# The first feed-forward dealt out over the first attention's passes

**Profiler page.** How to read it: one execution, slowest core, us unless ns; L and a number is a source line. 1 busy time by engine, 2 the same in 40 slices (tenths; PEclk the granted TensorE clock), 3 DMA queues, 4 the chain that set the end, 5 groups by cost and what they waited for, 6 DMA issues and landing times.

```text
span 1168.9 us, 17599 instructions
## 1 busy us (share of the span) xinstructions
PE 965.7 (83%) x5750; PEld 602.6 (52%) x5794; DVE 904.3 (77%) x1787; ACT 638.8 (55%) x1027; POOL 146.6 (13%) x267
## 2 busy tenths in 40 slices
PE   2776787778777786699689789999999999999765
PEld 1544233333333333344577567777777777777433
DVE  5967899999999999575345267878887887788597
ACT  0568677777777777444111155555555555555533
POOL 5420000000000000022100000101001010110022
PEclk8878556565556557699699899999999999999978
DMA  4400799999999999910000300000000000000000
GB/s 144 158 1 1 131 193 186 181 190 185 181 189 185 181 190 185 224 44 0 1 1 1 108 1 1 1 1 1 1 1 1 1 2 1 1 1 1 1 10 28
DMA packets 277659, 85.05 MB, mean 73 GB/s; under 512 B 266848, under 2 KB 274272, under 8 KB 277344
## 3 DMA queue, kind: packets, MB, share of 16 engines
q1 hardware_dynamic: 273712, 78.40, 34.1%
q10 hardware_dynamic: 3888, 5.91, 1.5%
HBM read 16.14 MB, written 1.05 MB: 15 GB/s over the span
## 4 chain that ended last, share of the span: by engine, by line
PE 47%; issue 37%; DVE 6%; POOL 5%; ACT 3%; DMA 1%; POOLq 1%; ACTq 0%; DVEq 0%; SPq 0%
PE PS L674 10%; PE PS L653 9%; PE PS L663 5%; PE PS L630 5%; PE PS L685 5%; PE PS L575 3%; POOL arena L288 2%; PE PS L584 2%; PE PS L641 2%; PE PS L519 1%; PE PS L525 1%; DMA arena<-in_x 1%; ACT arena L788 1%; PE PS L562 1%; POOL arena L297 1%
## 5 line engine op out<-in xcount | busy, mean ns | idle before, releaser
L1127 DVE TENSOR_SCALAR_CACHE_REDUCE arena<-PS,arena 128x1024 f32<-128x1024 f32 x256 | 334.0, 1313 | 18.5 <-PE PS L456 7.9
L855 ACT ACTIVATE arena<-arena 128x2048 int16<-128x2048 f32 x128 | 256.3, 2002 | 95.9 <-POOL arena L288 95.9
L456 PE MATMUL PS<-arena 128*128 128x512 bf16 x472 | 230.2, 579 | 83.5 <-DVE arena L1127 69.6
L938 ACT ACTIVATE arena<-arena 128x512 f32<-128x512 f32 x128 | 92.4, 722 | 171.4 <-DVE arena L1298 171.4
L653 PE MATMUL PS<-arena 128*128 128x512 f32 x256 | 131.9, 597 | 0.0
L456 PEld LDWEIGHTS PS<-arena 128*128 (+1 forms) x512 | 32.9, 108 | 187.2 <-DVE arena L1127 158.1
L674 PE MATMUL PS<-arena 128*128 128x256 f32 x512 | 127.2, 391 | 1.3 <-ACT arena L948 1.3
L476 PEld LDWEIGHTS PS<-arena 128*128 128x128 f16 x2048 | 82.3, 107 | 69.0 <-issue 57.0
L674 PEld LDWEIGHTS PS<-arena 128*128 128x128 f32 x512 | 92.3, 189 | 31.5 <-ACT arena L948 21.4
L1295 DVE SCALAR_TENSOR_TENSOR arena<-PS,arena 128x512 f32<-128x512 f32 x128 | 95.8, 748 | 1.5 <-POOL arena L323 0.8
L323 POOL TENSOR_TENSOR arena<-arena 128x2 f32<-128x2 f32 x64 | 44.6, 698 | 377.5 <-DVE arena L1282 377.5
(11 more groups left out here) (171 smaller groups left out, 1300.9 us busy)
## 6 DMA issues: line engine op xcount, KB each, us to landing
arena<-in_ctxT SPq DMA_DIRECT2D x4, 512.0 KB, 11.1
arena<-arena SPq DMA_TRANSPOSE x128, 4.5
arena<-in_Wq SPq DMA_DIRECT2D x1, 2048.0 KB, 7.6
arena<-in_Wo SPq DMA_DIRECT2D x1, 2048.0 KB, 13.0
arena<-in_x ACTq DMA_DIRECT2D x1, 1024.0 KB, 10.3
arena<-in_Wg SPq DMA_DIRECT2D x1, 1024.0 KB, 5.8
arena<-in_Wu SPq DMA_DIRECT2D x1, 1024.0 KB, 8.3
arena<-in_Wd SPq DMA_DIRECT2D x1, 1024.0 KB, 10.2
```

The source lines that it names most:

```text
L456: last = nc.tensor.matmul(bank(2 * half + n), QT[:, bass.ds(u, 1), :].rearrange("p a b -> p (a b)"), kT[:, (h % H0) // 2, half * 1024 + n ...
L855: nc.scalar.activation(e16[:, h % 4, :], nS[:, h % 2, :], ACT.Exp, bias=nb1[:, h % 2:h % 2 + 1], scale=-1.0, accum_out=sA[:, bass.ds(u, 1) ...
L938: nc.scalar.activation(sE[:, j % 2, :], sS[:, j % 2, :], ACT.Exp, bias=st[:, 260 + j % 4:261 + j % 4], accum_out=st[:, 264 + j % 4:265 + j ...
L1127: V.tensor_scalar(nS[:, h % 2, half * 1024:(half + 1) * 1024], PS[:, 2 * half:2 * half + 2, :].rearrange("p a b -> p (a b)"), nsq[:, bass. ...
```

**Timings so far.**

| what | value |
|---|---|
| device time, median of 3 runs | 1169.45 us (1168.93 to 1170.82) |
| the profiled execution | 1170.74 us, its span 1168.9 us |
| busy over the span: TensorE, VectorE, ScalarE, GpSimd | 965.7, 904.3, 638.8, 146.6 us |
| granted TensorE clock, mean of the span | 0.822 of full speed |
| attention 0 | about 133 to 487 us |
| keys and values of attention 1 | about 488 to 558 us |
| projection and feed-forward 0 | about 558 to 662 us |

**Computes.**

```python
x = x + jnp.tanh(g_xattn[0]) * _L0_xattn_ref(_layernorm(x), ctx_2048, ...)   # attention 0
x = x + jnp.tanh(g_ffn[0])   * _L0_ffn_ref(_layernorm(x), w1, w3, w2)        # feed-forward 0
x = x + jnp.tanh(g_xattn[1]) * _L1_xattn_ref(_layernorm(x), ctx_2048, ...)   # attention 1
x = x + jnp.tanh(g_ffn[1])   * _L1_ffn_ref(_layernorm(x), ...)               # feed-forward 1

# attention 0: 16 heads of 16, every row attends to all 2048 context rows
    attn = jnp.einsum('bhqd,bhkd->bhqk', q, k)          # q, k, v fake-quantized to 8 bits
    attn = jax.nn.softmax(attn.astype(jnp.float32), axis=-1)
    attn = _fq_unsigned(attn, axis=-1)
    out = jnp.einsum('bhqk,bhkd->bhqd', attn, v)
    ...
    return out @ Wp + bp

# feed-forward 0: w1, w3 [682, 256], w2 [256, 682], each rounded to -1, 0, 1 times its mean size
    h1 = jnp.einsum('bsd,hd->bsh', x, w1q)
    h3 = jnp.einsum('bsd,hd->bsh', x, w3q)
    g = jax.nn.silu(h1) * h3
    return jnp.einsum('bsh,dh->bsd', g, w2q)
```

**Change tried.** Feed-forward 0, with the projection and the residual ahead of it, is no longer a stage. It is cut into pieces, one for a step (slot), and batch b's pieces stand in the steps 34 + 32 b to 69 + 32 b, that is over the attention passes of the next batch; the last batch's pieces stand in the stage that makes the keys and values of attention 1. On TensorE the piece stands at the head of the step, ahead of the values matmuls and the scores. Its PSUM banks are 4 and 5 in attention 0, and 6 and 7 in the stage behind it. The hidden layer is made in six pieces of 128 rows (two TensorE pieces each: w1, w3) instead of three of 256, so ScalarE's tanh and VectorE's gate take 256 columns at a time instead of 512. The ternary passes move to VectorE's steps 4 to 28 of attention 0. The bias of the projection is added to x once, ahead, by GpSimd. The hardware loops of attention 0 are unrolled on all engines. The layer norm's small clears (`on_its_own`) and the copies of the attention's output (`onS`) go away.

```diff
+        def ffn0_bank(S, k):
+            return bank(k + (4 if S < NU else 6))
+
+        def ffn0_slots(S):
+            return [(b, S - 34 - 32 * b) for b in range(NB) if 0 <= S - 34 - 32 * b < 36]
+
+        LAST_SLOT = 34 + 32 * (NB - 1) + 36
...
 
+            po.wait_ge(gates, 1)
+            po.wait_ge(ld_tern, 96)
+            po.wait_ge(q0_xn, NT)
+            po.tensor_tensor(bp0, bp0, st[:, 4:5].to_broadcast([P, D]), op=ALU.mult).then_inc(x_gb, 1)
+            po.wait_ge(x_gb, 1)
+            po.tensor_tensor(x, x, bp0.unsqueeze(1).to_broadcast([P, NT, D]), op=ALU.add).then_inc(x_bias, 1)
...
+
             def exponent_bias(u, h):
                 po.wait_ge(nb_read, u + 1)
                 po.tensor_tensor(nb1[:, h % 2:h % 2 + 1], nb0[:, h % 2:h % 2 + 1], st[:, 506:507], op=ALU.add).then_inc(nb_ready, 1)
 
-            with po.Fori(0, NT) as tile:
-                for h in range(H0):
-                    exponent_bias(tile * H0 + h, h)
+            def ffn0_norms(S):
+
+                for b, s in ffn0_slots(S):
+                    if s == 6:
+                        po.wait_ge(n1_var, b + 1)
+                        po.tensor_tensor(st[:, 232:234], st[:, 230:232], st[:, 128:130], op=ALU.pow).then_inc(n1_rstd, 1)
+                    if s == 30:
+                        po.wait_ge(n2_var, b + 1)
+                        po.tensor_tensor(st[:, 232:234], st[:, 230:232], st[:, 128:130], op=ALU.pow).then_inc(n2_rstd, 1)
+
+            exponent_bias(0, 0)
+            exponent_bias(1, 1)
+            for S in range(NU):
+                if S + 2 < NU:
+                    exponent_bias(S + 2, S + 2)
+                ffn0_norms(S)
...
+            def columns(S, src, done):
+                for c in range(NC):
+                    for a in range(2):
+                        last = nc.tensor.transpose(ffn0_bank(S, 0)[:, (2 * c + a) * P:(2 * c + a + 1) * P], src[:, a, c * P:(c + 1) * P], idf)
+                last.then_inc(done, 1)
+
+            def project(S, b, a):
+                if a == 0:
+                    pe.wait_ge(on_Ts, b + 1)
+                    if b:
+                        pe.wait_ge(ct_used, b)
+                for c in range(NC):
+                    last = nc.tensor.matmul(ffn0_bank(S, 1)[:, a * D:(a + 1) * D], onT[:, c, a * P:(a + 1) * P], Wp[:, c, :],
+                                            start=(c == 0), stop=(c == NC - 1))
+                if a:
+                    last.then_inc(pr_y, 1)
+
+            def hidden(S, b, j, w, k):
+
+                if k == 0:
+                    pe.wait_ge(xn_Ts, b + 1)
+                    if j >= 2:
+                        pe.wait_ge(c_g, HB * b + j - 1)
+                for c in range(NC):
+                    last = nc.tensor.matmul(ffn0_bank(S, 1 - j % 2)[:, k * 2 * P:(k + 1) * 2 * P],
+                                            w[:, c, j * P:(j + 1) * P], xnT[:, c, :], start=(c == 0), stop=(c == NC - 1))
+                if k:
+                    last.then_inc(c_h, 1)
+
+            def contract(S, b, a, j0):
+                pe.wait_ge(c_g, HB * (b + 1))
+                for j in range(j0, j0 + 3):
+                    last = nc.tensor.matmul(ffn0_bank(S, 1)[:, a * D:(a + 1) * D], hT[:, j, a * P:(a + 1) * P], w2T[:, j, :],
+                                            start=(j == 0), stop=(j == HB - 1))
+                if (a, j0) == (1, 3):
+                    last.then_inc(ct_y, 1)
+
+            def ffn0(S):
+
+                for b, s in ffn0_slots(S):
+                    if s == 0:
+                        pe.wait_ge(o_used, 2 + 4 * (b + 1))
+                        if b:
+                            pe.wait_ge(c_g, HB * b)
+                        columns(S, ON[:, 2 * b:2 * b + 2, :], on_T)
+                    elif s in (2, 3):
+                        project(S, b, s - 2)
+                    elif s == 8:
+                        pe.wait_ge(n1_xn, b + 1)
+                        if b:
+                            pe.wait_ge(xq_Ts, b)
+                        columns(S, xn, xn_T)
+                    elif 10 <= s < 22:
+                        hidden(S, b, (s - 10) // 2, (w1T, w3T)[s % 2], s % 2)
+                    elif 24 <= s < 28:
+                        contract(S, b, (s - 24) // 2, 3 * (s % 2))
+                    elif s == 34:
+                        pe.wait_ge(n2_xn, b + 1)
+                        pe.wait_ge(on_Ts, min(b + 2, NB))
+                        columns(S, xn, xq_T)
+
...
+                scores(u, 0)
+                scores(u, 1)
+            for u in range(NU):
+                if u == 40:
+                    pe.wait_ge(tern_done, 3)
+                ffn0(u)
+                if u >= 2:
+                    values(u - 2)
+                if u + 3 < NU:
+                    scores(u + 3, 0)
+                    scores(u + 3, 1)
+            values(NU - 2)
+            values(NU - 1)
...
+                ffn0(NU + 2 * t)
+                ffn0(NU + 2 * t + 1)
                 if t:
                     k1_transposes(t - 1)
             k1_transposes(NK - 1)
+            for S in range(NU + 2 * NK, LAST_SLOT):
+                ffn0(S)
...
-            pe.wait_ge(tern_done, 3)
...
+            def columns(S, b, dst, full, done):
+                act.wait_ge(full, b + 1)
+                nc.scalar.activation(dst, ffn0_bank(S - 1, 0).rearrange("p (c n) -> p c n", c=NC), ACT.Copy).then_inc(done, 1)
+
+            def half_tanh(S, b, j):
+
+                act.wait_ge(c_h, HB * b + j + 1)
+                nc.scalar.activation(hT[:, j, :], ffn0_bank(S - 1, 1 - j % 2)[:, 0:2 * P], ACT.Tanh, scale=0.5).then_inc(c_e, 1)
+
+            def ffn0(S):
+
+                for b, s in ffn0_slots(S):
+                    if s == 1:
+                        columns(S, b, onT, on_T, on_Ts)
+                    elif s == 9:
+                        columns(S, b, xnT, xn_T, xn_Ts)
+                    elif 12 <= s < 24 and s % 2 == 0:
+                        half_tanh(S, b, (s - 12) // 2)
+                    elif s == 35:
+                        columns(S, b, xqT[:, b, :, :], xq_T, xq_Ts)
+
+            exps(0)
+            for u in range(NU):
+                if u + 1 < NU:
+                    exps(u + 1)
+                ffn0(u)
...
+            def residual(S, b, gate, full, used):
+
+                xb = x[:, 2 * b:2 * b + 2, :]
+                dve.wait_ge(full, b + 1)
+                V.scalar_tensor_tensor(out=xb, in0=ffn0_bank(S - 1, 1).rearrange("p (a n) -> p a n", a=2), scalar=st[:, gate:gate + 1],
+                                       in1=xb, op0=ALU.mult, op1=ALU.add).then_inc(used, 1)
+                dve.wait_ge(used, b + 1)
+                for a in range(2):
+                    ins = V.bn_stats(st[:, 216 + 6 * a:222 + 6 * a], x[:, 2 * b + a, :])
+                link(ins)
+
+            def variances(var_done):
+                for a in range(2):
+                    ins = V.bn_aggr(st[:, 234 + 2 * a:236 + 2 * a], st[:, 216 + 6 * a:222 + 6 * a])
+                link(ins)
+                V.tensor_scalar(st[:, 230:232], st[:, 235:239:2], 1e-5, None, op0=ALU.add).then_inc(var_done, 1)
+
+            def normalized(b, rstd_done, free, count, done):
+                dve.wait_ge(rstd_done, b + 1)
+                if count:
+                    dve.wait_ge(free, count)
+                for a in range(2):
+                    last = V.tensor_scalar(xn[:, a, :], x[:, 2 * b + a, :], st[:, 234 + 2 * a:235 + 2 * a], st[:, 232 + a:233 + a],
+                                           op0=ALU.subtract, op1=ALU.mult)
+                last.then_inc(done, 1)
+
+            def gated(S, b, j):
+
+                h = hT[:, j, :]
+                pair = ffn0_bank(S - 2, 1 - j % 2)
+                dve.wait_ge(c_e, HB * b + j + 1)
+                link(V.scalar_tensor_tensor(out=h, in0=h, scalar=1.0, in1=pair[:, 0:2 * P], op0=ALU.add, op1=ALU.mult))
+                V.tensor_tensor(h, pair[:, 2 * P:4 * P], h, op=ALU.mult).then_inc(c_g, 1)
+
+            def ffn0(S):
+
+                for b, s in ffn0_slots(S):
+                    if s == 4:
+                        residual(S, b, 4, pr_y, pr_used)
+                    elif s == 5:
+                        variances(n1_var)
+                    elif s == 7:
+                        normalized(b, n1_rstd, xq_T, b, n1_xn)
+                    elif 13 <= s < 25 and s % 2:
+                        gated(S, b, (s - 13) // 2)
+                    elif s == 28:
+                        residual(S, b, 5, ct_y, ct_used)
+                    elif s == 29:
+                        variances(n2_var)
+                    elif s == 31:
+                        normalized(b, n2_rstd, xn_T, b + 1, n2_xn)
+
+            dve.wait_ge(gates, 1)
             dve.wait_ge(tern_s, 1)
+            least(0, 0)
+            least(0, 1)
+            least(1, 0)
+            least(1, 1)
+            for u in range(NU):
+                if u + 2 < NU:
+                    least(u + 2, 0)
```

(142 more changed lines are left out.)

74 lines of the change are left out of this document (13 added, 61 removed).

**After the run.** The kernel now needs 3.8% less time.

| | before | after |
|---|---|---|
| device time, median | 1169.19 us | 1124.49 us (1123.92 to 1129.35, 4 runs) |
| ratio | | 0.9624, 95% interval 0.9596 to 0.9652 |
| start to first scores matmul | 118.3 us | 116.7 us |
| attention 0 (to the first keys matmul) | 369.2 us | 406.8 us |
| keys and values of attention 1 | 72.9 us | 89.7 us |

The time fell by 3.8%. It lies in the range that the forecast gave, 1118 to 1188 us, but the fall of 44.7 us is two and a half times the 17.6 us of the forecast. The first scores matmul of the kernel before starts at 118.3 us, some 15 us earlier than the 133 us given ahead for attention 0.

The account below looks back on a forecast made before the run. VectorE was taken to bound attention 0, TensorE the keys' stage. Removing feed-forward 0's 101.6 us, less 27 (last batch), 43 (VectorE's work) and 14 (TensorE's pieces), gains 17.6 us: 1152 us, range 1118 to 1188.

Parts of the forecast that it names:

- What binds attention 0: Attention 0: VectorE binds it, busy 95.7 of 100 us, against TensorE's 78.3 at a granted clock of 0.59.
- The way to slower: Attention 0: clock stays near 0.59, each batch's 23 us become about 35, about 1209 us in all; slower 0.27.
- The term for TensorE's pieces: Attention 0: pieces delay the next scores; at a clock of about 0.8, about 5 us a batch lost, 14 us.
- The term for VectorE's work: Attention 0: three quarters of 45.8, 34 us, plus nine ternary passes, 9 us, come on the path; 43 us.
- The term for the last batch: Keys' stage, no room on TensorE: a quarter of 93.6, 23 us, plus about 4 us of latency; 27 us.

**Why the forecast had the direction and missed the size.**

The main cause of the gain: projection and feed-forward 0 were a stage of their own, 101.6 us in which nothing of attention 0 could run. As pieces they come back as 37.6 us in attention 0 and 16.8 us in the keys' stage, so 47.2 us are gained; 1.6 us at the start and -2.2 us behind make the 46.6 us of the spans. They come back so cheaply because VectorE binds attention 0: of the pieces there only VectorE's own work and the few TensorE pieces that outlast VectorE's reads make it longer.

What failed is the size of the sum's terms. Three losses were priced too high (the last batch, TensorE's pieces, VectorE's work), and one gain, the unrolled loops, was put at nothing.

- **What binds attention 0.** The forecast said VectorE. Right. With VectorE's added passes narrowed to 16 columns, its busy time fell by 21.7 us and attention 0 by 19.3 us, from 406.8 to 387.5. With each of TensorE's added pieces replaced by one short matmul, attention 0 fell only by 7.3 us, to 399.5.
- **The way to slower, a TensorE clock that stays at 0.59 of full speed.** It did not happen. The clock was 0.86 in the stretch with pieces (0.8 had been expected), and the pieces are the cause: with one short matmul in place of each it was 0.66 there. The scores' mean over the whole attention fell from 579 to 488 ns, and so made room for the pieces. The Trainium skill, page "TensorE: Matmul & The Clock Gate", part 1, puts it so: "the default state is throttled, and activity releases the throttle." By that sentence the denser stretch gets the full clock, and the trace agrees: 1.00 in a stretch with pieces of the hidden layer where the kernel before had 0.53. Pieces a little shorter than the real ones did not need all of it: with chains of small matmuls of 0.8 to 0.9 us the clock was 0.70 and attention 0 took 403.6 us, no more than the 406.8 of the real ones.
- **The term for TensorE's pieces: forecast 14 us, measured 7.** This step failed in size. The forecast set scores, piece and values of one step against VectorE's two reads of that step, at a clock of 0.8, and charged about 5 us for every batch. The clock is not 0.8 throughout. It was 1.00 over most of each batch's hidden layer; in such a step TensorE had the scores ready 0.25 us before VectorE could read them, and the piece cost nothing. The cost stands in six steps around which the clock was 0.50 to 0.74, 6.1 us together. To compare within one step was sound: with longer chains of small matmuls in place of the pieces, a chain of 1.95 us made VectorE wait 1.12 us in its step. VectorE's own pieces hid little of TensorE's: with them narrowed, VectorE idled only 2.5 us more.
- **The term for VectorE's work: forecast 43 us, measured 37.5** (busy 373.8 us against 336.3 in the kernel before with its loops unrolled). Mis-sized: the three quarters were taken from a stretch of 116 us that also held the start of attention 1 (45.8 us busy, 42.0 in the stage alone), and the change drops the separate bias pass and the clears.
- **The term for the last batch: forecast 27 us, measured 16.8.** The largest miss. The stage is bound by TensorE, as was said: with short matmuls in place of the batch's it fell from 89.7 to 76.5 us. But a quarter of 93.6 us was too much, since that stretch too held the start of attention 1; the stage alone has 82.6, a quarter is 20.6 us. And the 4 us of latency that were added on top didn't come: the stage had 5.6 us of TensorE idle time before (72.9 - 67.3) and has 5.1 now, its length grew by less than the batch's work.
- **A term that was left out: the unrolled loops.** The diff showed them, and the forecast gave no reason for leaving them out. The kernel before with nothing but its loops unrolled takes 1162.81 us against 1169.0 (ratio 0.9926 to 0.9959), with attention 0 7.1 us shorter, of which 6.3 us lie where VectorE divides the heads out. That they are worth as much in the changed kernel is taken over from this run, not measured.

The sum now closes: 101.6 less 37.5 of VectorE's work, less 7.2 of its added idle time, less 16.8 in the keys' stage, plus 7.1 of unrolling, less 0.6 elsewhere, is 46.6 us. Against the forecast of 17.6 the differences are 10 (keys' stage), 7 (TensorE's pieces), 7 (unrolling) and 5.5 (VectorE's work): four misses, all on the same side, which add up to the 29 us with the 0.6 us elsewhere taken off.

What stays open is what the real pieces would cost if the clock had stayed at 1.2 GHz, as both the real pieces and the chains of small matmuls raised it. One step gives a hint: a piece that ran at the lower clock (1.91 us) made VectorE wait 1.14 us. Taken for all 54 pieces of projection, hidden layer and contraction that would be 62 us, an estimate from this one step and well under the 105 us of the forecast's way to slower; even so it would have used up the gain. Another place for the piece within TensorE's step wasn't tried.

**What to carry to other kernels.**

A stage that one engine binds can take in another stage's work on the other engines cheaply: price the bound engine's part in full (here 37.5 of 44.7 us), and for another engine's piece ask whether it fits, at the clock granted in that step, between the release of a buffer and the moment at which the bound engine wants it again. Where it fitted it cost nothing; where the clock was low it cost 0.4 to 2.3 us. Cut the stretch from which a price is taken at the stage's own first and last instruction; a quarter of a window that reaches 14 us into the next stage made two terms too large. And give a number to every part of a diff: loops that are unrolled on a bound engine are worth measuring alone.

**What the runs showed of the hardware.**

- TensorE's clock answers to work that is added to a stage: with float32 pieces in 21 of the 36 slots of a batch (1.03 us for one of the hidden layer) the granted clock went from 0.59 to 0.86 in the stretch with pieces, with one short bf16 matmul in place of each to 0.66, and with chains of 16-column bf16 matmuls of 0.8 to 0.9 us to 0.70. More work on TensorE thus made the work that was already there faster (scores 1.03 to 0.60 us for a half), and TensorE's busy share of attention 0 did not rise (75.5% against 75.9% or a little more).
- In hardware loops VectorE took 16.1 us over 15 places from dividing the heads out to its next read of the scores, in straight code 9.8 us. Attention 0 was 7.1 us shorter in straight code, and the way from one read of the scores to the next was not.
